# Attention turned in tiles of two by two, two of its copies on VectorE, the second query among the scores, six dense experts ahead of the slots

## The chip, the cores and the metric

The kernel runs on one core of a Trainium2 chip. The metric is device time in microseconds (us) of one execution. The profile gives one execution: its span (from the first to the last instruction), the engines' work in it, and the clock that TensorE was granted (1.00 is 2.4 GHz, 0.50 is 1.2 GHz).

## What is computed

One transformer layer on 1024 tokens of width 128: cross-attention on 6404 context rows with one head and a key mask, then a mixture of 8 experts of which each token takes 2.

```python
x = x + xattn(layernorm(x), ctx, mask)          # residual
x = x + ffn(layernorm(x))                       # residual

def xattn(query, key_value, key_mask):
    Q, K, V = query @ Wq + bq, key_value @ Wk + bk, key_value @ Wv + bv
    scores = where(key_mask, Q @ K.T / sqrt(128), -1e9)
    return softmax(scores) @ V @ Wo + bo

def ffn(x):                                     # T = 1024, E = 8, inner width 256
    scores = softmax(x @ gate_w.T)              # 4 groups of 2 experts, 2 best groups,
    topk_ids, topk_w = grouped_topk(scores)     # then the 2 best experts, weights normalised
    combine = zeros((T, E)).at[arange(T)[:, None], topk_ids].add(topk_w)
    gate, up = split(einsum('th,eih->tei', x, w13))
    return einsum('tei,ehi->th', silu(gate) * up * combine[:, :, None], w2)
```

With the inputs here only the last context rows, no more than 1280, are attended to, so a loop over blocks of 1280 keys runs once.

## The kernel before

Tokens lie in 8 tiles of 128, keys of a block in 10 tiles. Every engine has its program written out by hand, and each executes its own in that order; semaphores tie them together. Products that need full precision are made of three products of a high and a low part (`product`, L974 to L976).

**Scores.** For each token tile i, `scores(i, n)` makes three pieces (512, 512 and 256 keys) in PSUM. VectorE's `score_low(i)` (L698) adds the mask, takes the extreme and writes `prob`; ScalarE's `exponent(i)` (L500) makes the exponentials. The first four tiles alternate between two groups of three banks, low_banks and high_banks; tiles 4 to 7 all use low_banks, so tile i + 1 waits until tile i has been reduced. The query comes in halves: `query(0)` for tiles 0 to 3, `query(1)` for 4 to 7, each followed by `query_high` on ScalarE (L505) and `query_low` on VectorE (L684).

**Turning and values.** The tokens are in three sets, tiles 0 to 3, 4 and 5, 6 and 7. `STEPS` lists 20 steps. In `turn(n)` (L1024) TensorE transposes four tiles of `prob` into one of two banks (mid_banks); a copy brings the bank into the ring `p_t` (`turned(n)`, L496, always on ScalarE); `values(n)` (L1033) multiplies it by the keys into the bank of its set. Set 0 turns its four token tiles of one key tile at each step, sets 1 and 2 two token tiles of two key tiles. In TensorE's loop over n, the scores of tiles 4 to 7 are spread among the first ten steps: two pieces after steps 1, 3, 5 and 7, the third after the next turn.

**After attention.** For each set: `value_copy` on ScalarE, `output(s)` on TensorE, `attended(s)` (L812) and `squares(s)` on VectorE (the residual and the statistics of the second norm), `root_offset` on GpSimd (L374 to L381), `raw(s)` and `gates(s)` on TensorE (the gate's logits), `route(s)` on VectorE (the choice of two experts), `ranks(s)` on TensorE and `places(s)` on VectorE (L746 to L753), which says where each row goes. VectorE's `ahead` and `lead` are the parts of `route`.

**Experts.** Set 1 is dense: all eight experts are computed for its two tiles (`gate_product`, `up_product`, `down_product`, L1185). The other six tiles are routed: GpSimd scatters each row twice into the DRAM buffer slots_d (L450, 12 scatters), which had been blanked by one large DMA after the weights were split; GpSimd does the splitting (L425, L427) during attention. SyncE then fetches 19 slot tiles, and TensorE runs gate, up and down for each (L1213, L1228, L1240). GpSimd scatters each result into inner_d (L477), SyncE and ScalarE fetch it back into `inner_n` (it lies in `p_t`), and VectorE adds (L965, L966). `SOONER` dense experts come before the slots: ScalarE weighs their output, GpSimd sums it (L473). The others come behind the slots, weighed and summed by VectorE (L909). The output is written in three parts.

Of the kernel before, what the change touches and what calls it, by code (L numbers as in the profile page):

```python
# [14 lines left out]
P = 128  # L15
HALF = 512
BT = 10
# [6 lines left out]
SETS = ((0, 4), (4, 6), (6, 8))  # L24
SOONER = 5
CUTS = (0, 4, 11, 19)
# [27 lines left out]
def xattn_ffn(nc, x, mask_c, mask_r, ctx_t, ctx_n, weights, cols, bo, w13_t, w2_t, out):  # L54
# [19 lines left out]
    with ExitStack() as ctx:  # L74
# [58 lines left out]
        def ring(n, width):  # L133
# [66 lines left out]
                      "q_ps q_hi q_lo k_ps k_hi k_lo bias_ok s_ps shift_ok moved_ok alpha_ok share_in "  # L200
                      "prob_ok t_ps t_ok pv o_ok o_ps x1_ok norm2_var norm2_rstd "
                      "norm2_x raw_ps raw_ok xn_ps xt2_hi xt2_lo logit_ps gap_b gap_ok "
# [12 lines left out]
         q_ps, q_hi, q_lo, k_ps, k_hi, k_lo, bias_ok, s_ps, shift_ok, moved_ok, alpha_ok, share_in,  # L215
         prob_ok, t_ps, t_ok, pv, o_ok, o_ps, x1_ok, norm2_var, norm2_rstd,
         norm2_x, raw_ps, raw_ok, xn_ps, xt2_hi, xt2_lo, logit_ps, gap_b, gap_ok,
# [10 lines left out]
        SET_BANK = (5, 6, 7)  # L228
        TURN_BANK, QUERY_BANK, WVO_BANK, NORMED_BANK, RANK_BANK = (3, 4), (5, 0), 4, 2, 5
        Y_BANK = (4, 6)  # L230
        SLOT_BANK, PROD_BANK, INNER_BANK = (5, 7), (2, 3), (4, 6)

        def size(s):
            return SETS[s][1] - SETS[s][0]

        STEPS = [(s, kt, min(HT // size(s), BT - kt)) for s in range(3) for kt in range(0, BT, HT // size(s))]
        LAST = [sum(s <= n for s, _, _ in STEPS) for n in range(3)]
        PLACES = ((0, 2), (2, D0), (D1, NT))
        BACK = ((0, 2), (2, D0), (D0, AT))
# [5 lines left out]
        def p_bank(n):  # L245

            return bank[3 + n % 2]

        def half(t, h):
# [30 lines left out]
        def read_blocks(eng, register):  # L280
            eng.wait_ge(bounds_ok, 1)
            value = eng.value_load(bounds[0:1, 0:1], min_val=1, max_val=BLOCKS)
            eng.reg_alu(register, value, 0, ALU.add)
# [197 lines left out]
        def _(act):  # L481
# [8 lines left out]
            def turned(n):  # L490
                s, kt, kts = STEPS[n]
                wide = kts * size(s) * P
                act.wait_ge(t_ps, n + 1)
                if n >= RING_P:
                    act.wait_ge(pv, n - RING_P + 1)
                s_.activation(p_t[:, n % RING_P, 0:wide], p_bank(n)[:, 0:wide], ACT.Copy).then_inc(t_ok, 1)  # L496

            def exponent(i):
                act.wait_ge(shift_ok, i + 1)
                s_.activation(prob[:, i, :], prob[:, i, :], ACT.Exp, scale=-1.0, bias=shift[:, i:i + 1],  # L500
                              accum_out=part[:, i:i + 1]).then_inc(prob_ok, 1)

            def query_high(h):
                act.wait_ge(q_ps, h + 1)
                s_.activation(half(q_p[0], h), bank[QUERY_BANK[h]], ACT.Identity, bias=bq_c).then_inc(q_hi, 1)  # L505
# [37 lines left out]
            with act.Fori(0, register) as b:  # L543
# [16 lines left out]
                exponent(0)  # L560
                read_blocks(act, register)
                exponent(1)
                exponent(2)
                exponent(3)
                query_high(1)
                for n in range(LAST[2]):
                    turned(n)
                    if n == 1:
                        alphas(0)
                    if n in (3, 5, 7, 9):  # L570
                        exponent(HT + n // 2 - 1)
                    if n == LAST[0]:
                        alphas(1)
                        s_.activation(warm_a[:, :], zeros_b[0:1, 0:1], ACT.Silu)
                    if n == LAST[0] + 1:
                        value_copy(0)
                    if n == LAST[0] + 3:
                        raw(0)
                    if LAST[0] + 5 <= n < LAST[0] + 5 + size(0):
                        norm_apply(n - LAST[0] - 5)  # L580
                    if n == LAST[1] + 1:
                        value_copy(1)
                    if n == LAST[1] + 3:
                        raw(1)
# [85 lines left out]
        def _(dve):  # L670
# [30 lines left out]
            LEADS = (0, 1, 2)  # L701

            def small(s, at):
                return bank[SET_BANK[s]][:, at:at + size(s) * E].rearrange("p (t n) -> p t n", n=E)
# [52 lines left out]
            with dve.Fori(0, register) as b:  # L757
# [57 lines left out]
                def squares(s):  # L815
                    dve.wait_ge(x1_ok, SETS[s][1])
                    norm_stats(chain, x1, those(s), norm2_var)

                for i in range(HT):
                    score_low(i)  # L820
                    if i == 0:
                        read_blocks(dve, register)
                moving(0)
                query_low(1)
                score_low(4)
# [8 lines left out]
                dve.wait_ge(later_ok, 8)  # L834
                route(0)
                attended(1)
                squares(1)
                places(0)
                dve.wait_ge(xt2_hi, 1)
                v.tensor_tensor(columns(xt_p[1], 1), bank[NORMED_BANK][:, 0:DENSE * P], f(columns(xt_p[0], 1)),  # L840
                                ALU.subtract).then_inc(xt2_lo, 1)
                dve.wait_ge(logit_ps, 2)
                ahead(1)
                lead(1)
                dve.wait_ge(norm2_rstd, 3)
                v.tensor_tensor(gap[:, D0:D1], gap[:, D0:D1], rstd[:, D0:D1], ALU.mult).then_inc(gap_b, 1)
                attended(2)

# [62 lines left out]

            squares(2)
            gated(0)
# [55 lines left out]
        def _(pe):  # L969
# [27 lines left out]
            def query(h):  # L997
                pe.wait_ge(xt_ok, h + 1)
                if h:
                    pe.wait_ge(shift_ok, HT - 1)  # L1000
                mm(bank[QUERY_BANK[h]], wq, half(xt, h), start=True, stop=True).then_inc(q_ps, 1)
# [14 lines left out]
            def turn(n):  # L1016

                s, kt, kts = STEPS[n]
                pe.wait_ge(prob_ok, SETS[s][1])
                if n > 1:  # L1020
                    pe.wait_ge(t_ok, n - 1)
                for k in range(kts):
                    for i in range(size(s)):
                        last = nc.tensor.transpose(tile(p_bank(n), k * size(s) + i),  # L1024
                                                   tile(prob[:, SETS[s][0] + i, :], kt + k), ident[:, :])
                last.then_inc(t_ps, 1)

            def values(n):
                s, kt, kts = STEPS[n]
                wide = size(s) * P  # L1030
                pe.wait_ge(t_ok, n + 1)
                for k in range(kts):
                    last = mm(bank[SET_BANK[s]][:, 0:wide], keys_n[:, kt + k, :],  # L1033
                              p_t[:, n % RING_P, k * wide:(k + 1) * wide], start=kt + k == 0, stop=kt + k == BT - 1,
                              skip_group_check=True)
                last.then_inc(pv, 1)
# [55 lines left out]
            with pe.Fori(0, register) as b:  # L1092
# [20 lines left out]
                for i in range(HT):  # L1113
                    for n in range(3):
                        scores(i, n)
                    if i == 0:
                        normed_first(1)
                query(1)
                pe.wait_ge(n_in, 16)
# [193 lines left out]
```

## Time and profile before

| | us |
|---|---|
| median of 3 runs | 127.83 (126.37 to 128.96) |
| the profiled execution | 128.22 |
| its span | 126.4 |
| TensorE busy | 110.0 (87%), granted clock 0.948 on average |
| VectorE, ScalarE, GpSimd busy | 70.4, 63.7, 69.9 |
| chain that ended last, by engine | TensorE 62%, GpSimd 10%, ScalarE 7%, VectorE 7% |

The page gives shares over the whole span. The stages are to be told apart by time: projections and the first scores up to 21 us, attention to 65, dense experts and scatters to 79, slots from 82 to 114, the last experts and the sums to the end. A row of a timeline gives the start, the length, the engine, the line and the operation; in square brackets stands the idle time before it and what ended it. In the chain of work that ended last each piece is what set the time just then.

### The profile page before, as it was taken

How to read it: one execution, taken by the hardware profiler on the slowest of the kernel's cores; microseconds unless marked ns; L12 is line 12 of the kernel's file. 1: busy time of each engine (PE TensorE's matmuls, PEld its weight loads, DVE VectorE, ACT ScalarE, POOL GpSimd, SP SyncE). 2: the span in 40 equal slices, each digit the busy share in tenths (PEclk: the TensorE clock that was granted, in tenths of full speed). 3: DMA queues.
4: the chain of work that ended last, by engine and by line, in shares of the span. 5: the costliest groups of instructions: out<-in, count | busy, mean ns of one | idle time of the engine just before them, and what ended most of it. 6: DMA issues, size and time to landing. Idle time of an engine off the chain costs nothing.

```text
span 126.4 us, 2332 instructions
## 1 busy us (share of the span) xinstructions
PE 110.0 (87%) x656; PEld 87.4 (69%) x656; DVE 70.4 (56%) x239; ACT 63.7 (50%) x154; POOL 69.9 (55%) x102
## 2 busy tenths in 40 slices
PE   6589999299999998999978989199999999979930
PEld 2154686286776667878958889188888888869920
DVE  0683778717814522575278897017675576633682
ACT  0414868744466496487733645146555665433100
POOL 7487337999992009310678787620566666676000
PEclk9967999859999999999999999958999999999995
DMA  3933980000019999993011021255511111111443
GB/s 112 313 109 63 435 373 0 0 5 3 0 27 315 270 149 205 198 156 53 0 42 63 21 68 42 64 126 129 127 48 42 44 51 58 42 42 61 128 169 125
DMA packets 13804, 13.52 MB, mean 107 GB/s; under 512 B 1392, under 2 KB 12016, under 8 KB 13664
## 3 DMA queue, kind: packets, MB, share of 16 engines
q1 hardware_dynamic: 11792, 10.33, 34.1%
q0 software_dynamic: 992, 2.05, 4.9%
q10 hardware_dynamic: 1008, 1.00, 2.3%
q8 instruction: 6, 0.10, 0.3%
q14 instruction: 6, 0.05, 0.1%
HBM read 7.54 MB, written 5.83 MB: 106 GB/s over the span
## 4 chain that ended last, share of the span: by engine, by line
PE 62%; POOL 10%; ACT 7%; DVE 7%; issue 6%; DMA 3%; PEldq 2%; SPq 0%; PEld 0%; DVEq 0%; POOLq 0%
PE low_banks L974 8%; POOL slots_d L450 8%; PE low_banks L975 7%; PE low_banks L976 7%; PE high_banks L1033 7%; PE mid_banks L1024 6%; PE mid_banks L1240 3%; PE high_banks L1240 3%; PE low_banks L995 2%; PEldq L287 2%; PE high_banks L1213 2%; ACT prob L500 2%; ACT p_t L496 2%; DMA slots_d<-row,place_i 2%; PE low_banks L1228 2%
## 5 line engine op out<-in xcount | busy, mean ns | idle before, releaser
L477 POOL DMA_INDIRECT inner_d<-prob,target_i x19 | 18.2, 959 | 13.1 <-issue 7.4
L1033 PE MATMUL high_banks<-p_t,keys_n 128*128 128x256 f32 (+1 forms) x60 | 20.6, 452 | 0.0
L496 ACT ACTIVATE p_t<-mid_banks 128x512 f32<-128x512 f32 x20 | 11.9, 594 | 12.7 <-PE mid_banks L1024 12.7
L1024 PEld LDWEIGHTS mid_banks<-ident,prob 128*128 128x128 f32 x80 | 10.3, 149 | 7.5 <-issue 6.7
L698 DVE CUSTOM_DVE_ANT_0 prob<-low_banks,key_bias 128x1280 f32<-128x1280 f32 x6 | 8.9, 1491 | 10.7 <-PE low_banks L976 10.7
L1024 PE MATMUL mid_banks<-ident,prob 128*128 128x128 f32 x80 | 12.7, 287 | 2.2 <-ACT prob L500 2.2
L450 POOL DMA_INDIRECT slots_d<-row,place_i x12 | 11.9, 992 | 4.1 <-issue 2.9
L927 DVE TENSOR_TENSOR prob<-prob,low_banks 128x256 f32<-128x256 f32 x19 | 8.0, 421 | 9.9 <-ACT prob L634 9.8
L634 ACT ACTIVATE prob<-low_banks 128x256 f32<-128x256 f32 x19 | 7.3, 384 | 11.6 <-PE low_banks L976 11.5
L500 ACT ACTIVATE prob<-prob,shift 128x1280 f32<-128x1280 f32 x8 | 10.9, 1360 | 1.9 <-DVE shift L698 1.9
L427 POOL TENSOR_TENSOR w_p_lo<-w_f,w_p_hi 128x512 fp32r<-128x512 f32 x8 | 10.2, 1278 | 0.6
L1033 PEld LDWEIGHTS high_banks<-p_t,keys_n 128*128 128x128 f32 x60 | 9.9, 190 | 0.5
L595 ACT ACTIVATE prob<-low_banks 128x512 f32<-128x512 f32 x8 | 4.8, 595 | 9.9 <-PE low_banks L976 9.9
L974 PE MATMUL low_banks<-w_p_hi,q_p_hi 128*128 x19 | 9.7, 510 | 0.0
L374 POOL TENSOR_TENSOR rstd<-var,neg_half 128x4 f32<-128x4 f32 (+1 forms) x5 | 4.6, 915 | 8.2 <-DVE var L680 8.1
L974 PE MATMUL low_banks<-k_p_hi,q_p_hi 128*128 128x512 f32 (+1 forms) x18 | 8.8, 487 | 0.0
L932 DVE TENSOR_TENSOR q_p_lo<-high_banks,q_p_hi 128x128 fp32r<-128x128 f32 x19 | 5.4, 285 | 5.0 <-ACT q_p_hi L622 5.0
L975 PE MATMUL low_banks<-w_p_lo,q_p_hi 128*128 x19 | 7.9, 418 | 0.0
L976 PE MATMUL low_banks<-w_p_hi,q_p_lo 128*128 x19 | 7.8, 412 | 0.0
L1213 PE MATMUL high_banks<-ident,prob 128*128 128x128 f32 x19 | 5.5, 290 | 2.6 <-DMA prob<-slots_d 2.6
L974 PE MATMUL low_banks<-q_p_hi,w_p_hi 128*128 128x256 f32 x24 | 7.4, 309 | 0.0
L436 POOL TENSOR_TENSOR base<-x_b,new_share 128x512 f32<-128x512 f32 x2 | 2.1, 1041 | 8.5 <-DVE new_share L804 8.5
(200 smaller groups left out, 286.4 us busy)
## 6 DMA issues: line engine op xcount, KB each, us to landing
slots_d<-blank SPq DMA_DIRECT2D x1, 3185.0 KB, 23.2
w_f<-in_w_t SPq DMA_DIRECT2D x1, 2048.0 KB, 8.9
prob<-slots_d SPq DMA_DIRECT2D x19, 65.0 KB, 2.0
w_f<-in_w_t SPq DMA_DIRECT2D x1, 1024.0 KB, 6.7
keys_n<-in_ctx_n SPq DMA_DIRECT2D x1, 640.0 KB, 4.4
keys_t<-in_ctx_t SPq DMA_DIRECT2D x2, 256.0 KB, 4.3
p_t<-inner_d SPq DMA_DIRECT2D x2, 256.0 KB, 3.6
out<-x SPq DMA_DIRECT2D x3, 128.0 KB, 1.9
```

The lines of the kernel that those rows point to most:

```text
L427: g.tensor_tensor(w_p[1][:, e, :], w_f[:, e, :], f(w_p[0][:, e, :]), ALU.subtract).then_inc(w_lo, 1)
L450: g.indirect_dma_start(slots_d, bass.IndirectOffsetOnAxis(ap=place_i[:, k, t:t + 1], axis=0), row[:, k, t, :], None).then_inc(rows_sent, 16)
L477: g.indirect_dma_start(inner_d, bass.IndirectOffsetOnAxis(ap=target_i[:, j:j + 1], axis=0), inner[:, j, :], None).then_inc(inner_sent, 16)
L496: s_.activation(p_t[:, n % RING_P, 0:wide], p_bank(n)[:, 0:wide], ACT.Copy).then_inc(t_ok, 1)
L500: s_.activation(prob[:, i, :], prob[:, i, :], ACT.Exp, scale=-1.0, bias=shift[:, i:i + 1], accum_out=part[:, i:i + 1]).then_inc(prob_ok, 1)
L698: v.tensor_tensor_reduce(prob[:, i, :], score_banks(i)[:, 0:KB], key_bias[:, :], -SCALE, HIGHEST, ALU.add, ALU.min, shift[:, i:i + 1]).the ...
L974: mm(out, lhs[0], rhs[0], start=start, stop=False, **grouped)
L975: mm(out, lhs[0], rhs[1], start=False, stop=False, **grouped)
L976: return mm(out, lhs[1], rhs[0], start=False, stop=stop, **grouped)
L1024: last = nc.tensor.transpose(tile(p_bank(n), k * size(s) + i), tile(prob[:, SETS[s][0] + i, :], kt + k), ident[:, :])
L1033: last = mm(bank[SET_BANK[s]][:, 0:wide], keys_n[:, kt + k, :], p_t[:, n % RING_P, k * wide:(k + 1) * wide], start=kt + k == 0, stop=kt + ...
L1213: nc.tensor.transpose(bank[SLOT_BANK[j % 2]][:, 0:P], slots[:, j, 0:P], ident[:, :]).then_inc(slot_ps, 1)
```

## The change

- `STEPS` is now made of pairs: each step turns two token tiles of two key tiles. Set 0 has five steps for tiles 0 and 1, then five for tiles 2 and 3. A step waits for the exponents of its own pair, no longer for those of the whole set. A value step of set 0 is two products of 256 columns in place of one of 512.
- The copies of steps 1 and 2 are made by VectorE (after `score_low(3)`, before `moving(0)`), with a semaphore of their own; ScalarE copies the others.
- `query(1)` is made after the scores of token tile 1, into a bank of mid_banks, which turning step 0 then waits for. Its high part is made before exponent 1, its low part after `score_low(1)`. Exponents 2 and 3 come after ScalarE's copy of step 0, `alphas(0)` after step 3.
- `places(0)` comes before `attended(1)`; `attended(2)` and `squares(2)` come before `lead(1)`.
- `SOONER` is 6 in place of 5.

```diff
-SOONER = 5
+SOONER = 6
-        STEPS = [(s, kt, min(HT // size(s), BT - kt)) for s in range(3) for kt in range(0, BT, HT // size(s))]
+        PAIRS = [(s, t) for s in range(3) for t in range(SETS[s][0], SETS[s][1], 2)]
+        STEPS = [(s, t, kt) for s, t in PAIRS for kt in range(0, BT, 2)]
         LAST = [sum(s <= n for s, _, _ in STEPS) for n in range(3)]
+        DVE_STEPS = (1, 2)
+        def copied(eng, n):
+            taken = sum(step <= n for step in DVE_STEPS)
+            eng.wait_ge(t_ok, n + 1 - taken)
+            if taken:
+                eng.wait_ge(t_dve, taken)
@@ ScalarE
                 exponent(0)
                 read_blocks(act, register)
+                query_high(1)
                 exponent(1)
-                exponent(2)
-                exponent(3)
-                query_high(1)
                 for n in range(LAST[2]):
-                    turned(n)
-                    if n == 1:
+                    if n not in DVE_STEPS:
+                        turned(n)
+                    if n == 0:
+                        exponent(2)
+                        exponent(3)
+                    if n == 3:
                         alphas(0)
@@ VectorE
+            def turned(n):
+                dve.wait_ge(t_ps, n + 1)
+                v.tensor_copy(p_t[:, n % RING_P, :], p_bank(n)).then_inc(t_dve, 1)
-                for i in range(HT):
-                    score_low(i)
-                    if i == 0:
-                        read_blocks(dve, register)
+                score_low(0)
+                read_blocks(dve, register)
+                score_low(1)
+                query_low(1)
+                score_low(2)
+                score_low(3)
+                for n in DVE_STEPS:
+                    turned(n)
                 moving(0)
-                query_low(1)
                 score_low(4)
...
                 route(0)
+                places(0)
                 attended(1)
                 squares(1)
-                places(0)
...
                 ahead(1)
+                attended(2)
+                squares(2)
                 lead(1)
...
-                attended(2)
...
-            squares(2)
             gated(0)
@@ TensorE
             def query(h):
                 pe.wait_ge(xt_ok, h + 1)
-                if h:
-                    pe.wait_ge(shift_ok, HT - 1)
             def turn(n):
-                pe.wait_ge(prob_ok, SETS[s][1])
+                pe.wait_ge(prob_ok, t + 2)
+                if n == 0:
+                    pe.wait_ge(q_lo, 2)
                 if n > 1:
-                    pe.wait_ge(t_ok, n - 1)
+                    copied(pe, n - 2)
             def values(n):
-                pe.wait_ge(t_ok, n + 1)
+                copied(pe, n)
+                if n == 0:
+                    pe.wait_ge(shift_ok, HT)
                         scores(i, n)
                     if i == 0:
                         normed_first(1)
-                query(1)
+                    if i == 1:
+                        query(1)
```

## Rows read from the trace of the kernel before

**Rows 1.** Windows: stretch, length; busy PE, PEld, DVE, ACT, POOL; granted clock; DMA share, GB/s

```profile
59.64:61.08 1.44, 1.44 (x11) 1.31 (x10) 1.26 (x9) 1.44 (x5) 1.09 (x3) 1.00 0.00 0
75.81:78.14 2.33, 2.33 (x23) 2.33 (x22) 1.67 (x6) 1.12 (x5) 1.72 (x3) 1.00 0.17 57
24.40:28.00 3.60, 3.56 (x13) 3.21 (x14) 0.75 (x1) 1.76 (x4) 3.52 (x4) 0.53 0.02 5
22.20:24.40 2.20, 0.00 (x0) 0.00 (x0) 2.01 (x4) 1.80 (x5) 2.04 (x4) 1.00 0.00 0
82.60:86.00 3.40, 3.40 (x13) 2.75 (x12) 1.12 (x4) 1.35 (x5) 0.64 (x1) 0.50 0.56 126
65.00:66.80 1.80, 1.01 (x9) 0.80 (x7) 1.61 (x8) 0.60 (x1) 1.50 (x2) 1.00 0.22 74
```

**Rows 2.** Timeline of TensorE at the first slots

```profile
81.84 0.33 PE L1213 MATMUL high_banks<-ident,prob 128*128 128x128 f32 x1 [2.65 <-DMA prob<-slots_d]
...
86.36 0.48 PE L974 MATMUL low_banks<-w_p_hi,q_p_hi 128*128 x1
```

**Rows 3.** Timeline of TensorE from the second query to the first turns

```profile
21.11 1.08 PE L1001 MATMUL low_banks<-xt,w_all 128*128 128x512 f32 x2
24.44 1.87 PE L1024 MATMUL mid_banks<-ident,prob 128*128 128x128 f32 x8 [2.25 <-ACT prob L500]
```

**Rows 4.** The chain that ended last, in attention: start, length, what

```profile
31.46 0.23 PE low_banks L974
...
32.85 0.44 PE mid_banks L1024 x4
33.64 0.86 PE high_banks L1033 x2
...
58.03 0.87 PE high_banks L1033 x4
```

**Rows 5.** Timeline of GpSimd around the scatters into slots_d

```profile
60.92 0.25 POOL L381 TENSOR_SCALAR offset<-leaning 128x2 f32<-128x2 f32 x1
62.05 1.26 POOL L450 DMA_INDIRECT slots_d<-row,place_i  x1 [0.89 <-ACT xn L517]
...
77.59 0.96 POOL L450 DMA_INDIRECT slots_d<-row,place_i  x1 [0.30 <-issue]
```

**Rows 6.** Timeline of ScalarE at exponent 1

```profile
19.24 1.37 ACT L500 ACTIVATE prob<-prob,shift 128x1280 f32<-128x1280 f32 x1 [0.90 <-DVE shift L698]
```

**Rows 7.** Timeline of VectorE: reduction 3, `moving(0)`, `attended(1)`, `gated(0)`, the first sum

```profile
21.31 1.49 DVE L698 CUSTOM_DVE_ANT_0 prob<-high_banks,key_bias 128x1280 f32<-128x1280 f32 x1 [0.36 <-PE high_banks L976]
...
22.84 0.88 DVE L792 TENSOR_TENSOR moved<-shift,least 128x4 f32<-128x4 f32 x1
23.75 0.52 DVE L793 COPY least<-shift 128x4 f32<-128x4 f32 x1
...
58.13 0.61 DVE L812 SCALAR_TENSOR_TENSOR x<-high_banks,inv,base 128x128 f32<-128x128 f32 x2 [1.62 <-PE high_banks L1043]
...
68.10 0.69 DVE L897 TENSOR_TENSOR prob<-prob,low_banks 128x512 f32<-128x512 f32 x1 [0.30 <-PE low_banks L976]
...
121.58 0.41 DVE L965 TENSOR_TENSOR x<-x,p_t 128x256 f32<-128x256 f32 x1
```

**Rows 8.** Timeline of GpSimd's splitting of the weights

```profile
22.43 1.27 POOL L427 TENSOR_TENSOR w_p_lo<-w_f,w_p_hi 128x512 fp32r<-128x512 f32 x1
...
26.23 1.28 POOL L427 TENSOR_TENSOR w_p_lo<-w_f,w_p_hi 128x512 fp32r<-128x512 f32 x1
```

**Rows 9.** Timeline of SyncE: the blanking of slots_d, the fetch of the results

```profile
35.94 0.65 SPq L319 DMA_DIRECT2D slots_d<-blank  x1
...
117.46 1.19 SPq L340 DMA_DIRECT2D p_t<-inner_d  x2
```

**Rows 10.** DMA issues on the page: count, KB of one, median us to landing

```profile
slots_d<-blank SPq DMA_DIRECT2D x1, 3185.0 KB, 23.2
...
p_t<-inner_d SPq DMA_DIRECT2D x2, 256.0 KB, 3.6
```

More of the change, by code:

```diff
@@ L200, in xattn_ffn @@
                       "q_ps q_hi q_lo k_ps k_hi k_lo bias_ok s_ps shift_ok moved_ok alpha_ok share_in "
-                      "prob_ok t_ps t_ok pv o_ok o_ps x1_ok norm2_var norm2_rstd "
+                      "prob_ok t_ps t_ok t_dve pv o_ok o_ps x1_ok norm2_var norm2_rstd "
                       "norm2_x raw_ps raw_ok xn_ps xt2_hi xt2_lo logit_ps gap_b gap_ok "
@@ L215, in xattn_ffn @@
          q_ps, q_hi, q_lo, k_ps, k_hi, k_lo, bias_ok, s_ps, shift_ok, moved_ok, alpha_ok, share_in,
-         prob_ok, t_ps, t_ok, pv, o_ok, o_ps, x1_ok, norm2_var, norm2_rstd,
+         prob_ok, t_ps, t_ok, t_dve, pv, o_ok, o_ps, x1_ok, norm2_var, norm2_rstd,
          norm2_x, raw_ps, raw_ok, xn_ps, xt2_hi, xt2_lo, logit_ps, gap_b, gap_ok,
@@ L228, in xattn_ffn @@
         SET_BANK = (5, 6, 7)
-        TURN_BANK, QUERY_BANK, WVO_BANK, NORMED_BANK, RANK_BANK = (3, 4), (5, 0), 4, 2, 5
+        TURN_BANK, QUERY_BANK, WVO_BANK, NORMED_BANK, RANK_BANK = (3, 4), (5, 3), 4, 2, 5
         Y_BANK = (4, 6)
@@ L490, in turned @@
             def turned(n):
-                s, kt, kts = STEPS[n]
-                wide = kts * size(s) * P
                 act.wait_ge(t_ps, n + 1)
@@ L495, in turned @@
                     act.wait_ge(pv, n - RING_P + 1)
-                s_.activation(p_t[:, n % RING_P, 0:wide], p_bank(n)[:, 0:wide], ACT.Copy).then_inc(t_ok, 1)
+                s_.activation(p_t[:, n % RING_P, :], p_bank(n), ACT.Copy).then_inc(t_ok, 1)
             def exponent(i):
@@ L1016, in turn @@
             def turn(n):
-                s, kt, kts = STEPS[n]
-                pe.wait_ge(prob_ok, SETS[s][1])
+                s, t, kt = STEPS[n]
+                pe.wait_ge(prob_ok, t + 2)
+                if n == 0:
+                    pe.wait_ge(q_lo, 2)
                 if n > 1:
-                    pe.wait_ge(t_ok, n - 1)
[L1022 to L1025, printed above, removed]
+                    copied(pe, n - 2)
+                for k in range(2):
+                    for i in range(2):
+                        last = nc.tensor.transpose(tile(p_bank(n), 2 * k + i), tile(prob[:, t + i, :], kt + k), ident[:, :])
                 last.then_inc(t_ps, 1)
             def values(n):
-                s, kt, kts = STEPS[n]
-                wide = size(s) * P
-                pe.wait_ge(t_ok, n + 1)
-                for k in range(kts):
-                    last = mm(bank[SET_BANK[s]][:, 0:wide], keys_n[:, kt + k, :],
-                              p_t[:, n % RING_P, k * wide:(k + 1) * wide], start=kt + k == 0, stop=kt + k == BT - 1,
+                s, t, kt = STEPS[n]
+                at = (t - SETS[s][0]) * P
+                copied(pe, n)
+                if n == 0:
+                    pe.wait_ge(shift_ok, HT)
+                for k in range(2):
+                    last = mm(bank[SET_BANK[s]][:, at:at + 2 * P], keys_n[:, kt + k, :],
+                              p_t[:, n % RING_P, 2 * k * P:2 * (k + 1) * P], start=kt + k == 0, stop=kt + k == BT - 1,
                               skip_group_check=True)
```

## The prediction

> **What bounds the kernel now.** I read the page first. TensorE is busy for 87% of the span and the chain that ended last is TensorE's for 62% of it; the largest other part is GpSimd's (10%), of which the scatters into slots_d are 8%. So time is won in two ways: by closing a hole in TensorE's work, or by moving a stretch where TensorE waits for GpSimd. Then I read the windows for busy time and granted clock [rows 1]. Two holes are to be seen. From 22.2 to 24.4 TensorE does nothing, at full clock, and then it works from 24.4 to 28.0 at a granted 0.53, which is the lower level (1.2 GHz). The second comes before the slots: TensorE starts again at 81.84 after 2.65 us of idle time [rows 2] and has a granted 0.50 from 82.6 to 86.0 [rows 1]. Next I read each hole in TensorE's timeline. The first ends with the fourth exponent: turning step 0 needs all four token tiles, and starts at 24.44 after 2.25 us [rows 3]. The second ends with the landing of the first slot tile.
>
> Between the holes TensorE is the limit in attention. The chain shows one score round: six pieces of a score tile from 31.46 to 32.85, a turning step of 0.44 and the last three pieces up to 33.64, then 0.86 of values [rows 4]. The routed rows are paced by GpSimd: twelve scatters with one pass over the norms among them, from 62.05 to 77.59 and 0.96 more [rows 5].
>
> **The query and the first turns.** The second query goes from behind the four first score tiles to between the second and the third. Its two halves take 1.08 as shown, about 1.0 of issue [rows 3]. Today the scores end at 21.11; they will end at about 22.1. The high part of the query goes ahead of the second exponent on ScalarE, where 0.90 us are idle before 19.24 [rows 6], so that exponent keeps its place. TensorE needs only exponents 0 and 1 for step 0, both done by about 20.7, and the query's low part, done before. So it goes on without a hole. From 22.1: two turns of 0.44 give 22.97; six score pieces of 0.23 (1.39) give 24.36; a turn and three pieces (0.79) give 25.15; values, turn, values (0.86, 0.44, 0.86) give 27.31. That is where the next score tile (tile 5) can begin, against 31.46 today: 4.15 us, of which 2.25 is the hole, the rest the low clock less small gaps.
>
> **Smaller tiles in the turning.** Set 0 has ten steps before and ten after, each with four transposes. A value step becomes two products of 256 columns instead of one of 512. Four halves of 256 take 0.87 in the chain, the two halves of 512 take 0.86 [rows 4]: I price the ten steps at 0.1 in all. Neither a gain nor a loss above that is left, because sets 1 and 2 already run in this form. The extra weight loads lie under the products.
>
> **VectorE's copies.** This is the term that takes something back. Score tile 5 must wait until VectorE has reduced tile 4. VectorE starts a reduction about 0.2 after the scores end and spends 1.5 on it (21.31, next work at 22.84) [rows 7], so the fourth is done at 22.3 + 1.55 = 23.85. Now two copies of 512 columns stand there. No such copy is in the trace; the nearest row is a product of 512 columns with one operand in PSUM, 0.69 [rows 7]. The bounds are 0.6 and, if GpSimd holds it up for a long instruction, 1.9. I take 0.69, since the reductions out of PSUM run beside the same GpSimd work unstretched (1.49). Copy 1 ends at 24.55; copy 2 must await step 2 (24.36 + 0.44 and about 0.15) and ends at about 25.65. Then comes `moving(0)`, two instructions of four columns. They took 0.88 and 0.52 [rows 7], and the first ended at 23.72, just after GpSimd's 22.43 + 1.27 [rows 8]: they waited for GpSimd. The same will happen again. The subtraction comes free when GpSimd's cast ends at 26.2; the copy then runs into GpSimd's next, 26.23 to 27.51 [rows 8]. Tile 4's reduction runs from 27.55 to 29.1, and TensorE, ready at 27.31, stands 1.75 us. If the copy slips in before 26.23, the reduction ends at 27.95 and the stall is 0.6; with no wait at all it would be about 0.2. I take the longer one, as both instructions were held in the trace.
>
> The Trainium skill (SBUF — State Buffer, "two separate sides") says that VectorE and GpSimd share a pair of ports under an exclusive lock for a whole instruction, taken by VectorE for two SBUF inputs or a 2-port mode; VectorE: DVE Perf Modes, "Why PSUM operands drop a tier", says that an operand in PSUM rules that mode out. By these rules `moving(0)` is held, as its rows show, and the two new copies are not; no row here shows such a copy.
>
> Gain at the start of score tile 5: 4.15 - 1.75 - 0.1 = 2.3 us. ScalarE's exponents 2 and 3 now stand behind its copy of step 0 and end near 26.1; they are wanted for step 5, after 31, so they cost nothing. `sums(0)` with GpSimd's holds takes about 2.4 on VectorE, to 31.4, and tile 5's scores end at about 31.4 too: no new wait, but no slack. From there to 57 the order on TensorE is as before, and the 2.3 is carried.
>
> **Places ahead of the second set.** `places(0)` is nine instructions in 1.44 us from 59.64 [rows 1]. It goes to about 56.95 on today's clock, so it ends at 58.4 and `attended(1)`, which starts at 58.13 [rows 7], comes 0.3 later. What hangs on that: the norm of set 1, whose offset GpSimd computes at 60.92 before it can leave the loop; scatters start at 62.05 [rows 5]. Early places therefore release nothing, and the scatters start at 62.05 - 2.3 + 0.3 = 60.05. The bounds are 0.3 of loss and, if places were what they waited for, 0.6 of gain. The blanking of slots_d, issued at 35.94 and landed 23.2 later [rows 9, 10], is done at 59.15 and its start (behind GpSimd's splitting of the weights) doesn't move: just early enough, but it caps this gain at 2.85. `attended(2)` and `squares(2)` ahead of `lead(1)` end about 0.8 earlier and the raw turn with them, in place of a TensorE wait in 65.0 to 66.8 [rows 1]; but the choice of set 2 still comes after `lead(1)` on VectorE, and six scatters stand ahead of its norm on GpSimd. I count 0.
>
> **Six experts ahead.** A dense expert is 2.33 us of TensorE (75.81 to 78.14) [rows 1]. The slot tiles arrive at 81.84 - 2.0 = 79.85. The five experts end at today's 79.04 - 2.3 = 76.75, one more makes 79.05, and 0.8 us of hole are left of 2.65. After such a gap (65.0 to 66.8, with 0.8 idle) the clock was 1.00 [rows 1]. So the slots begin at full clock. Today the third slot product starts 86.36 - 81.84 = 4.52 after the first turn [rows 2]. At full clock: turn, the down product of expert 5 and the second turn 1.1, product 0.8, wait for ScalarE's weighing (0.6) and the second high part 0.5, product 0.8, turns 0.3: 3.5. Gain 1.0; bounds 0.5 and 1.2. The seventeen that follow keep their pace. Gain there: 2.0 + 1.0 = 3.0. GpSimd's sixth sum ends near 82, four us before its first scatter of slot results.
>
> **The end.** With one expert less behind the slots TensorE and VectorE finish at 121.66 - 3.0 - 2.33 = 116.3. But the rows of slot results are fetched from 117.46 on and land about 3.6 later, at 121.1, while the first sum starts at 121.58 [rows 7, 9, 10]. The fetch moves by 3.0 to 118.1, and the sum follows it: 3.4 gained, not 5.3. The end is now set by GpSimd's scatters and the fetch.
>
> Sum: 2.3 - 0.3 + 1.0 + 0.4 = 3.4 us. The profiled execution took 128.22 with a span of 126.4; it becomes 124.8. The median of the runs shown is 0.4 lower, 127.83, so I forecast 124.4.
>
> **The rivals.**
> 1. No second hold: `moving(0)` slips through, the stall is 0.6 or less. Attention gains 3.45 to 3.9, but the scatters are capped by the blanking at 2.85 instead of 2.0: 0.85 more, 123.5. For it: the gap before GpSimd's next start is of the same size as VectorE's own step. Against: both instructions were held before. 0.23.
> 2. The clock falls in the new stall. It fell after 2.2 us of idle time and not after 0.8; 1.75 lies between, nearer the first. Against: around this stall TensorE is fully busy. Price: what the low stretch 24.4 to 28.0 costs, some 1.7 us: 126.1. 0.18.
> 3. The slots start no better than today (the extra expert meets a late slot or the clock is low all the same): the terms 1.0 and 0.4 go, 125.8. 0.10.
> 4. The other side: the granted clock falls at the new stall and stays low through attention. Each us at 1.2 GHz costs half a us where TensorE is the limit; it decides from 6.8 us on (3.4 / 0.5), and 12 us of it, up to set 1, would cost 6: 130.4. Both low stretches in the trace last under 4 us in full work, which speaks against it. 0.05.
>
> **How the numbers follow.** My forecast has 0.44. Within 2% (2.6 us, about what a measurement of this kernel can tell from no change) begins at 125.3. Faster: nearly all of the forecast and rival 1, a little of 3: 0.66. Same: rivals 2 and 3 and the rest of the forecast: 0.28. Slower: 0.06. The range goes from below rival 1 with the better bounds (0.6 at the scatters, 0.2 at the slots) to rival 2 with the worse slot bound: 122.7 to 126.6.
>
> **What would show it.** TensorE has no hole at 22; the granted clock is 1.00 from 22 to 27. The copies take 0.6 to 0.7 each. A stall of 0.6 or 1.75 stands before score tile 5, released by VectorE's reduction. The scatters start near 60.0. TensorE waits about 0.8 for the first slot and has the full clock behind it. The first sum waits for the fetched rows, not for an expert. I am wrong if score tile 5 starts after 30, if the clock is low anywhere in 27 to 41, or if the sum is still released by the last expert.

## The result and the profile after

The changed kernel takes 125.55 us in the median of 20 runs (124.94 to 126.73), the kernel before 127.84 in 20 (126.13 to 129.79). The ratio is 0.989, with an interval of 0.985 to 0.993. The kernel before spreads over 3.7 us and the ratio takes the undisturbed, lower part of its runs, so it shows less than the medians do (0.982, 2.3 us). By either number the kernel is faster, by less than the 3.4 us that were forecast, and the gain stays inside the 2% of which the prediction speaks (0.28 on that). The profiled execution took 126.46, with a span of 124.7 against 126.4.

The page of the changed kernel: span, TensorE's busy time and its granted clock, and the chain that ended last.

```profile
span 124.7 us, 2394 instructions
PE 108.8 (87%) x676; PEld 89.6 (72%) x676; DVE 69.1 (55%) x239; ACT 62.9 (50%) x154; POOL 70.7 (57%) x103
PEclk9999999999999999999999999999999999999995
DMA slots_d<-blank 20%; POOL slots_d L459 8%; POOL w_p_lo L436 8%; DMA w_f<-in_w_t 7%; POOL inner_d L486 4%; DMA col<-in_cols 4%; POOL w_p_hi L434 4%; PE low_banks L990 2%; PE low_banks L992 2%; PE low_banks L991 2%; DMA slots_d<-row,place_i 2%; PE mid_banks L1258 2%; DMA inner_d<-prob,target_i 2%; PE high_banks L1203 2%; DMA prob<-slots_d 1%
```

Both stretches of low clock that the prediction names are gone. And the chain has another owner: it no longer runs through TensorE's attention but through the load of w13, GpSimd's splitting of it and then the blanking of slots_d, a transfer that alone makes 20% of the span. TensorE's timeline of the changed kernel, from the first turns to the slots:

```profile
22.91 1.03 PE L1040 MATMUL mid_banks<-ident,prob 128*128 128x128 f32 x8
...
28.26 0.50 PE L990 MATMUL low_banks<-k_p_hi,q_p_hi 128*128 128x512 f32 x1
...
45.77 1.16 PE L1060 MATMUL high_banks<-wvo,o_t 128*128 128x128 f32 x8 [0.30 <-ACT o_t L543]
...
71.39 1.16 PE L1203 MATMUL high_banks<-w_f,prob 128*128 128x128 f32 x8 [1.36 <-DVE prob L914]
...
77.07 1.16 PE L1203 MATMUL high_banks<-w_f,prob 128*128 128x128 f32 x8 [0.76 <-DVE prob L914]
...
81.62 0.33 PE L1231 MATMUL high_banks<-ident,prob 128*128 128x128 f32 x1 [1.07 <-DMA prob<-slots_d]
...
85.27 0.48 PE L990 MATMUL low_banks<-w_p_hi,q_p_hi 128*128 x1
```

The hole in front of the first turn is gone [rows 3]. Score tile 5 begins at 28.26 against 31.46 [rows 4]: 3.2 us earlier, though this execution as a whole runs late (its exponent 1 starts at 20.31, in [rows 6] at 19.24). The first slot tile is turned at 81.62 against 81.84 [rows 2]: 0.2 us earlier. The 3 us are lost between the two. GpSimd's timeline shows where:

```profile
58.22 0.23 POOL L390 TENSOR_SCALAR offset<-leaning 128x2 f32<-128x2 f32 x1
61.62 1.26 POOL L459 DMA_INDIRECT slots_d<-row,place_i  x1 [3.17 <-DMA slots_d<-blank]
...
77.25 0.96 POOL L459 DMA_INDIRECT slots_d<-row,place_i  x1 [0.30 <-issue]
```

The offset of set 1 is 2.7 us earlier than in [rows 5], the first scatter only 0.43: GpSimd stands 3.17 us, not 0.89, and what ends it is the blanking. SyncE's timeline with its issue, its wait for it, and the page's row for it:

```profile
36.41 0.64 SPq L328 DMA_DIRECT2D slots_d<-blank  x1
```

```profile
SPq L333 <- DMA slots_d<-blank: 24.3, 1, 24.3
```

```profile
slots_d<-blank SPq DMA_DIRECT2D x1, 3185.0 KB, 24.9
```

Issued 0.5 us later than in [rows 9] and landing 24.9 us behind its issue where [rows 10] has 23.2, it is done at 61.3.

### The profile page after: what moved, and what is told of

The parts are those of the page before. It is cut to its first block, busy times and chain, and to the rows that moved or that the text cites. A ratio compares the mean times of both kernels' runs of the same rounds, so it can differ in the third digit from the quotient of the medians.

```text
span 124.7 us, 2394 instructions
## 1 busy us (share of the span) xinstructions
PE 108.8 (87%) x676; PEld 89.6 (72%) x676; DVE 69.1 (55%) x239; ACT 62.9 (50%) x154; POOL 70.7 (57%) x103
## 4 chain that ended last, share of the span: by engine, by line
DMA 36%; POOL 25%; PE 17%; issue 10%; DVE 4%; ACT 2%; ACTq 1%; SPq 1%; POOLq 1%; DVEq 0%
DMA slots_d<-blank 20%; POOL slots_d L459 8%; POOL w_p_lo L436 8%; DMA w_f<-in_w_t 7%; POOL inner_d L486 4%; DMA col<-in_cols 4%; POOL w_p_hi L434 4%; PE low_banks L990 2%; PE low_banks L992 2%; PE low_banks L991 2%; DMA slots_d<-row,place_i 2%; PE mid_banks L1258 2%; DMA inner_d<-prob,target_i 2%; PE high_banks L1203 2%; DMA prob<-slots_d 1%
## 5 line engine op out<-in xcount | busy, mean ns | idle before, releaser
L1050 PE MATMUL high_banks<-p_t,keys_n 128*128 128x256 f32 x80 | 20.6, 381 | 0.0
L503 ACT ACTIVATE p_t<-mid_banks 128x512 f32<-128x512 f32 x18 | 10.7, 593 | 11.2 <-PE mid_banks L1040 11.2
L1050 PEld LDWEIGHTS high_banks<-p_t,keys_n 128*128 128x128 f32 x80 | 13.7, 191 | 1.0
L1040 PE MATMUL mid_banks<-ident,prob 128*128 128x128 f32 x80 | 11.9, 274 | 0.0
L1040 PEld LDWEIGHTS mid_banks<-ident,prob 128*128 128x128 f32 x80 | 9.7, 142 | 1.4
L990 PE MATMUL low_banks<-w_p_hi,q_p_hi 128*128 x19 | 9.1, 480 | 0.3 <-DVE q_p_lo L948 0.3
L990 PE MATMUL low_banks<-k_p_hi,q_p_hi 128*128 128x512 f32 (+1 forms) x18 | 7.9, 441 | 0.0
L1203 PE MATMUL high_banks<-w_f,prob 128*128 128x128 f32 x32 | 4.5, 285 | 3.8 <-DVE prob L914 3.8
L524 ACT ACTIVATE row<-x,offset,rstd 128x128 f32<-128x128 f32 x12 | 5.1, 483 | 4.5 <-POOL offset L390 4.5
## 6 DMA issues: line engine op xcount, KB each, us to landing
slots_d<-blank SPq DMA_DIRECT2D x1, 3185.0 KB, 24.9
```

The source lines that it names most:

```text
L503: s_.activation(p_t[:, n % RING_P, :], p_bank(n), ACT.Copy).then_inc(t_ok, 1)
L990: mm(out, lhs[0], rhs[0], start=start, stop=False, **grouped)
L1040: last = nc.tensor.transpose(tile(p_bank(n), 2 * k + i), tile(prob[:, t + i, :], kt + k), ident[:, :])
L1050: last = mm(bank[SET_BANK[s]][:, at:at + 2 * P], keys_n[:, kt + k, :], p_t[:, n % RING_P, 2 * k * P:2 * (k + 1) * P], start=kt + k == 0, s ...
```

## The experiments

In all short diffs `+` is against the changed kernel, unless said otherwise. Times are medians.

**The blanking earlier: e1, e2, e3.** The blanking moves behind the load of w13; e2 does the same to the kernel before; e3 only swaps it with the load of w2.

```diff
 sp.dma_start(w_f[:, :, :], w13_t).then_inc(w_in, 16)
+sp.wait_ge(blank_ok, 1)
+sp.dma_start(slots_d..., blank...).then_inc(blank_in, 16)      # e1, e2
 read_blocks(sp, register)
 sp.wait_ge(w_lo, E)
+sp.wait_ge(blank_ok, 1)
+sp.dma_start(slots_d..., blank...).then_inc(blank_in, 16)      # e3
 sp.dma_start(w2, w2_t).then_inc(w2_in, 16)
-sp.wait_ge(blank_ok, 1)
-sp.dma_start(slots_d..., blank...).then_inc(blank_in, 16)
```

> The changed kernel with the blanking of slots_d issued right behind the load of w13 (at about 12 us) in place of behind w2 (36.4). Theory 1 (the blanking's landing at 61.4 holds the scatters back): the first scatter starts about 0.9 us behind the offset of set 1, near 59.3 on the changed kernel's clock, 2.3 us earlier; set 2's norm on GpSimd, the combining weights and the slots follow, the TensorE idle time of 1.36 before the second down product shrinks; ratio to before 0.970 to 0.975. Theory 2 (the scatters wait for leaving the loop or for the places): first scatter within 0.3 us of 61.6, ratio 0.989 as it is. Theory 3 (the early blanking only collides with the load of w13): GpSimd's splitting starts later than 20.2 and part of the gain goes.

> The kernel before with the same early blanking and nothing else. Theory 1: before, the blanking landed at 59.2 and the scatters started at 62.05, so it wasn't waited for: ratio 1.00 (0.995 to 1.005), the 0.89 us between the offset and the first scatter stay. Theory 2 (the blanking already held the kernel before): scatters up to 0.9 us earlier, ratio 0.993 or less.

> The changed kernel with the blanking issued at the same 35.7 us but ahead of w2 and not behind it: a smaller dose of the same. Theory 1: it lands 3 to 6 us earlier, at 55 to 58, the scatters are released and the ratio is the same as with the early blanking, 0.970 to 0.976. Theory 2: 0.989 as it is.

e1: 124.01, ratio 0.979 (0.973 to 0.986). e2: 0.999 (0.995 to 1.003). e3: 123.56, ratio 0.977 (0.972 to 0.983). GpSimd's first scatter in e1, then in e3, and e3's blanking on the page:

```profile
59.17 1.26 POOL L459 DMA_INDIRECT slots_d<-row,place_i  x1 [0.90 <-ACT xn L524]
```

```profile
58.56 1.26 POOL L459 DMA_INDIRECT slots_d<-row,place_i  x1 [0.91 <-ACT xn L524]
```

```profile
slots_d<-blank SPq DMA_DIRECT2D x1, 3185.0 KB, 19.9
```

The 3.17 shrink to 0.90, as in the kernel before (the profile puts this rest down to ScalarE's `xn`; no run takes it apart). There, nothing is to be had (e2): the blanking wasn't waited for. Ahead of w2 the same 3185 KB land in 19.9 us, against 22.0 to 24.9 behind w2's 1024 KB (the spread comes under e4). The load of w13 beside e1's early blanking lands in 9.3 us, against 8.6 in the changed kernel, but in e11, whose blanking is late, it takes 9.3 too: no effect of the early blanking on it is shown.

**The size of the blanking: e10.** Twelve row groups more, behind the buffer, which nobody reads.

```diff
-slots_d = nc.dram_tensor("slots_d", (SLOTS + P, ROW), F32).ap()
+slots_d = nc.dram_tensor("slots_d", (SLOTS + 13 * P, ROW), F32).ap()
-             blank[:, :].unsqueeze(1).to_broadcast([P, SLOTS // P + 1, ROW])
+             blank[:, :].unsqueeze(1).to_broadcast([P, SLOTS // P + 13, ROW])
```

> The changed kernel with a blanking that is a quarter larger (61 row groups instead of 49, the twelve more lie behind the buffer and nobody reads them). Theory 1 (the landing is what the scatters wait for): by the rate of the blanking (3185 KB in 22 to 25 us) it lands 5 to 6 us later, the first scatter starts 5 to 6 us later, and so does the first slot tile; TensorE's hole ahead of it grows and the clock falls: 5 to 7 us above the changed kernel. Theory 2 (the landing isn't waited for): no more than 1 us above it.

> The changed kernel itself, beside the next three on one chip. Theory: the blanking lands anywhere from 22 to 25 us behind its issue and the first scatter starts right behind it, when it comes later than 0.9 us behind the offset: median 1 to 2 us above the kernel with the blanking ahead of w2.

e10: 129.60, ratio 1.014 (1.008 to 1.020); the changed kernel beside it (e9): 125.29, ratio 0.984 (0.978 to 0.991). GpSimd's first scatter and the page's row in e9:

```profile
59.55 1.26 POOL L459 DMA_INDIRECT slots_d<-row,place_i  x1 [2.55 <-DMA slots_d<-blank]
```

```profile
slots_d<-blank SPq DMA_DIRECT2D x1, 3185.0 KB, 24.1
```

GpSimd's first scatter, TensorE's second down product and the page's row in e10:

```profile
64.70 1.26 POOL L459 DMA_INDIRECT slots_d<-row,place_i  x1 [6.55 <-DMA slots_d<-blank]
```

```profile
74.50 2.08 PE L1203 MATMUL high_banks<-w_f,prob 128*128 128x128 f32 x8 [4.75 <-DVE prob L914]
```

```profile
slots_d<-blank SPq DMA_DIRECT2D x1, 3965.0 KB, 28.3
```

The transfer takes 4.2 us longer to land than in e9 and the kernel takes 4.3 us more in the medians, 3.8 by the ratios. The landing is on the path, about one for one. In the two profiles the difference is larger: e10's blanking was also issued 0.95 us later, its first scatter starts 5.2 us later, and the execution took 5.8 us more. My 5 to 7 us missed the medians. The wait that grew isn't the one I named: TensorE has no hole ahead of the first slot, but stands 4.75 us ahead of the second down product, and behind it the granted clock is 0.50 up to 80 (the product of eight takes 2.08, not 1.16).

**Attention alone: e4.** Five experts and VectorE's old order.

> Only the attention part of the change (pairs, two copies on VectorE, the query among the scores); five experts ahead and VectorE's order behind the first set as before. Theory 1: attention gains about 3 us, the scatters start at 61.5 whatever comes before, so 0.5 us or less arrives at the slots, and TensorE's hole ahead of the slots grows to about 5 us: ratio 0.994 to 1.000. Theory 2 (the gain is carried to the end): 0.975 to 0.98.

126.28, ratio 0.989 (0.980 to 0.999). My theory missed here. In its profile the blanking landed after 22.0 us, just in time for the scatters, and TensorE's hole ahead of the slots is 2.92, not 5:

```profile
59.91 1.26 POOL L459 DMA_INDIRECT slots_d<-row,place_i  x1 [0.89 <-ACT xn L524]
```

```profile
slots_d<-blank SPq DMA_DIRECT2D x1, 3185.0 KB, 22.0
```

So the cap isn't a fixed time. In the seven profiles with the order w2, blanking (49 groups) the landing is 22.0 (e4), 23.2, 23.9 (e11), 24.1, 24.2 (e8), 24.8 and 24.9 us behind the issue. e4's own time isn't explained by it: the execution with this landing took 126.28, near e15 and e5 (125.88 and 126.25, below), which also have five experts and a landing in time. What sets two of its runs, at 124.6 and 124.7, apart from the other four, at 126.3 to 127.3, stays open.

**Five experts or six: e5, e8, e15, e11.** e5 is e1 with five, e8 the changed kernel with five, e15 is e3 with five, e11 the kernel before with six (`SOONER` alone).

> The changed kernel with the early blanking and five experts ahead of the slots, not six. Theory (the sixth expert fills TensorE's hole and keeps the clock): the hole ahead of the first slot is 2.6 us or more and not 0.8, the clock falls to 0.50 behind it, the third slot product starts 4.5 us behind the first turn and not 3.6, one expert more stands behind the slots and the last sum waits for it again: 1.4 us above the early blanking with six, ratio to before 0.986 to 0.992. Rival (the hole is worth nothing since GpSimd paces the end): as with six, 0.979.

> The changed kernel with five experts ahead and the blanking where it is. Theory: the late blanking makes the hole ahead of the slots 3 to 5 us, the clock falls behind it; ratio 0.992 to 0.998, against 0.989 with six. Rival (with the scatters capped the sixth expert gives nothing): 0.989.

> The kernel before with six experts ahead of the slots and nothing else. Theory: the hole of 2.65 us takes the 2.33 us of an expert, the clock stays at 1.00 behind it, the third slot product comes 1.0 us earlier, and at the end the first sum waits for the fetch: 1.4 us less than before, ratio 0.985 to 0.992. Rival (the sixth expert only pays with the other parts): 0.997 or more.

e5: 126.25, ratio 0.987 (0.979 to 0.994), beside 123.64 and 123.60 of its neighbours with six (e6, e7, below). e8: 127.31, ratio 0.988 (0.980 to 0.995). Its profile has the forecast hole, 3.25 us ahead of the slots:

```profile
80.53 0.47 PE L1231 MATMUL high_banks<-ident,prob 128*128 128x128 f32 x1 [3.25 <-DMA prob<-slots_d]
```

But the ratio is not the 0.992 to 0.998 of my theory, it is that of the rival, and as good as the changed kernel's own (0.989, and 0.986 in e16). With the late landing, that the sixth expert gains anything is seen only in the medians (127.31, and 125.54 for the changed kernel on the same chip, e16). e11: 127.22 beside 127.80, ratio 0.996 (0.992 to 1.001). TensorE at the first turn and the third product of the slots, in e5 and in e11:

```profile
78.99 0.33 PE L1231 MATMUL high_banks<-ident,prob 128*128 128x128 f32 x1 [3.81 <-DMA prob<-slots_d]
...
83.52 0.60 PE L990 MATMUL low_banks<-w_p_hi,q_p_hi 128*128 x1
```

```profile
81.87 0.33 PE L1213 MATMUL high_banks<-ident,prob 128*128 128x128 f32 x1 [0.41 <-DMA prob<-slots_d]
...
85.50 0.48 PE L974 MATMUL low_banks<-w_p_hi,q_p_hi 128*128 x1
```

With five the hole is there and the third product comes 4.53 behind the first turn; with six 3.63, as forecast. In the kernel before this arrives with 0.6 us in the medians, less than the 1.4 expected, and its interval reaches no change.

**All on one chip: e13 to e16.** e13 is e3 again, e14 is e13 with all copies on ScalarE (`DVE_STEPS = ()`), e15 is e13 with five experts, e16 the changed kernel.

> The changed kernel with the blanking ahead of w2, now beside the changed kernel itself on one chip. Theory: where nothing waits for the landing, the scatters start 0.9 us behind the offset; 1.2 to 2.2 us below the changed kernel in the median. Rival (the early blanking gives under 0.5 us; what was seen was the chip): no difference.

> The same with all twenty copies on ScalarE. By the run before with the early blanking (copies on ScalarE as fast): within 0.5 us of the kernel with the blanking ahead of w2. Rival (VectorE's copies are worth something): 0.7 us or more above it.

> The same (copies on VectorE) with five experts ahead, not six. Theory: 1.5 to 2.7 us above the one with six: a hole near 3.5 us ahead of the slots, low clock behind it, the last sum waits for an expert. Rival (the sixth expert gives no more than the 0.5 us it gave the kernel before): 0.5 us.

> The changed kernel itself, beside the three. Theory: the first scatter right behind the landing of the blanking, 1 to 2.5 us later than GpSimd was ready; median 125.3 to 125.6.

| | median | range | ratio to before |
|---|---|---|---|
| e13 | 123.98 | 122.9 to 124.3 | 0.976 (0.970 to 0.983) |
| e14, no copies on VectorE | 124.04 | 122.6 to 125.2 | 0.972 (0.963 to 0.981) |
| e15, five experts | 125.88 | 125.0 to 127.3 | 0.995 (0.989 to 1.000) |
| e16, the changed kernel | 125.54 | 123.9 to 126.0 | 0.986 (0.975 to 0.996) |

e13 against e16: the late landing costs 1.6 us in the medians, 1.2 by the ratios, whose intervals overlap; on another chip e3 and e1 are 1.7 and 1.3 us below e9. e15 against e13: here the sixth expert is worth 1.9 us. In e16 GpSimd waits again:

```profile
60.30 1.26 POOL L459 DMA_INDIRECT slots_d<-row,place_i  x1 [3.23 <-DMA slots_d<-blank]
```

**VectorE's copies and order: e7, e14, e6.** e7 is e1 with all copies on ScalarE, e6 is e1 with VectorE's old order.

> The changed kernel with the early blanking, all twenty copies on ScalarE. Theory: the copy of step 1 comes behind exponents 2 and 3 on ScalarE, 2.7 us later than on VectorE, and turning step 3 and values 1 wait for it: a stall of TensorE near 2 us by 28, at least 1 us of it left at the end, ratio 0.985 to 0.992. Rival (VectorE's copies only hold up the reduction of tile 4 and gain nothing): ratio as with the early blanking or less, 0.979 or below.

> The changed kernel with the early blanking and VectorE's old order behind the first set (places(0) behind squares(1); attended(2) and squares(2) behind lead(1)). Theory: scatters 0.3 us earlier, TensorE waits 0.8 us again for the raw tiles of set 2; the whole within 0.5 us of the early blanking alone, ratio 0.975 to 0.983. Rival (the order is what makes the scatters and the combining weights early): 1 us or more slower, 0.987 or more.

e7: 123.60, ratio 0.961 (0.954 to 0.968), e6: 123.64, ratio 0.965 (0.958 to 0.972), side by side; the kernel before was at 128.10 beside them, so I compare the two with each other. And e14 equals e13. The copies on VectorE gain nothing, against my expectation for e7. They only move a stall. Without them turning step 3 waits for ScalarE's copy (TensorE in e14, the first fence); with them score tile 5 waits for VectorE (e16, the second).

```profile
26.59 0.63 PE L1040 MATMUL mid_banks<-ident,prob 128*128 128x128 f32 x4 [0.48 <-ACT p_t L503]
```

```profile
26.88 0.50 PE L990 MATMUL low_banks<-k_p_hi,q_p_hi 128*128 128x512 f32 x1 [0.61 <-DVE shift L707]
```

ScalarE's copy of step 1 does come late, behind exponents 2 and 3, but TensorE has the scores of tile 4 and the first values to do before it wants it: only 0.5 us of the delay reaches it. The new order behind set 1 costs and gains nothing that these runs can tell: no run has the new order beside e6 with all else equal on its chip, and e1, on another, is at 124.01.

**The pairs: e12.** e3, but step 0 waits for all four exponents again, and ScalarE makes exponents 2 and 3 first (the diff is against e3).

```diff
                 if n == 0:
                     pe.wait_ge(q_lo, 2)
+                    pe.wait_ge(prob_ok, HT)
...
                 exponent(1)
+                exponent(2)
+                exponent(3)
                 for n in range(LAST[2]):
-                    if n == 0:
-                        exponent(2)
-                        exponent(3)
```

> The changed kernel with the blanking ahead of w2, but turning step 0 waits for all four exponents again, and ScalarE makes exponents 2 and 3 before its first copy. Theory: TensorE's hole at 22 is back, 2.5 to 3.5 us long, with the low clock behind it, and the 3 us of attention are gone: 2.5 to 3.5 us above the kernel with the blanking ahead of w2 alone (123.56), ratio 0.995 to 1.005. Rival (the gain in attention comes from the query's place or the copies): less than 1 us above it.

129.20, ratio 1.005 (0.998 to 1.012). The hole is back:

```profile
24.38 1.07 PE L1040 MATMUL mid_banks<-ident,prob 128*128 128x128 f32 x8 [3.17 <-ACT prob L507]
```

Its twelve runs fall into two groups, three from 126.9 to 127.4 and nine from 129.0 to 129.7. The profiled one is of the lower group, and this group is 3.6 us above e3's median, just over the 2.5 to 3.5 expected; the 5.6 us between the medians carry 2 us of the upper group, whose executions weren't profiled. Not all of the 3.6 is the hole: VectorE's copies now come later, the second instruction of `moving(0)` takes 1.18, and TensorE stands 0.94 ahead of score tile 5, where e3 has 0.24.

## Why the prediction was right and wrong

**The first turns: right, and undersized.** TensorE has no hole and the full clock. The windows of the changed kernel (columns as in [rows 1]):

```profile
22.00:27.00 5.00, 5.00 (x34) 4.42 (x33) 4.13 (x9) 3.28 (x5) 4.76 (x7) 1.00 0.01 3
27.00:31.00 4.00, 4.00 (x24) 3.22 (x23) 3.12 (x8) 2.75 (x5) 3.84 (x5) 1.00 0.01 2
```

The gain at score tile 5 is 3.2 us, not 2.3, although this execution runs late; e3 and e13, with the same attention, begin the tile at 27.47 and 27.90. e12 shows that the pairs carry it.

**The stall: mechanism right, size wrong.** VectorE's copies took 0.68 and 0.69 (0.69 forecast), then `moving(0)` went through:

```profile
24.53 0.68 DVE L714 COPY p_t<-mid_banks 128x512 f32<-128x512 f32 x1
25.80 0.69 DVE L714 COPY p_t<-mid_banks 128x512 f32<-128x512 f32 x1 [0.59 <-PE mid_banks L1040]
26.41 0.19 DVE L805 TENSOR_TENSOR moved<-shift,least 128x4 f32<-128x4 f32 x1
26.64 0.17 DVE L806 COPY least<-shift 128x4 f32<-128x4 f32 x1
```

I took 1.75 us for the stall, by placing GpSimd's instructions where they stood before. They start with the landing of w13 and shift from execution to execution. The changed kernel's own profile has no stall, which is rival 1. In the others with the copies and the pairs it was 0.2 to 1.1 (0.23 in e13, 0.50 in e6, 0.61 in e16, 1.10 in e1). Both instructions can be held, as I had said: they take 0.48 and 0.53 in e16, 0.96 and 0.53 in e1, and even then the stall isn't 1.75.

**The step that failed: the start of the scatters.** "The blanking of slots_d ... is done at 59.15 and its start doesn't move: just early enough, but it caps this gain at 2.85." I took one landing, 23.2 us, as a constant, and let the cap count only for rival 1. It varies from 22.0 to 24.9. A start at 60.05 needs it within some 23.8 of its issue (35.94, and 0.3 from landing to scatter), and in five of the seven profiles it takes longer. The scatters started at 61.62, not 60.05. Price: 1.6 us in the medians (e13 against e16); e10 confirms that the landing counts about one for one. Rival 1 with its cap was therefore right in both halves of its mechanism and wrong in its price: the cap doesn't leave 2.85, it left 0.43.

A second wait hangs on it that I hadn't priced. GpSimd computes the norm of set 2 behind six scatters. VectorE waits for it in `places(2)`, with the combining weights and `gated(1)` behind it, and ScalarE with the third expert's silu. VectorE and ScalarE in the changed kernel:

```profile
69.99 0.16 DVE L765 TENSOR_TENSOR row<-gap,rstd 128x2 f32<-128x2 f32 x1 [0.83 <-POOL rstd L383]
```

```profile
70.59 1.65 ACT L524 ACTIVATE row<-x,offset,rstd 128x128 f32<-128x128 f32 x4 [4.46 <-POOL offset L390]
```

So TensorE's second down product waits 1.36 us, and 4.75 in e10, where e1 and e3 have 0.30. This is e3:

```profile
69.53 1.16 PE L1203 MATMUL high_banks<-w_f,prob 128*128 128x128 f32 x8 [0.30 <-DVE prob L914]
```

**Six experts: right in the wait and the clock, its worth less sure.** The hole is 1.07 (0.8 forecast), the clock 1.00, the third slot product 3.65 behind the first turn (3.5 forecast). In the medians it is worth 1.9 to 2.6 us where attention has become faster and the blanking lands in time (e15, e5), but in the kernel before only 0.6 (e11), and with the late landing the ratios show nothing (e8).

**The end: right.** The fetch and the first sum in the changed kernel, SyncE and VectorE:

```profile
116.35 0.81 SPq L349 DMA_DIRECT2D p_t<-inner_d  x2
```

```profile
119.92 0.41 DVE L981 TENSOR_TENSOR x<-x,p_t 128x256 f32<-128x256 f32 x1
```

3.57 us lie between them, against 4.12 in [rows 7, 9]: the sum waits for the fetched rows and no longer for an expert.

**The sum again.** Forecast 3.4. Up to the offset of set 1 the profile gives 2.7 for 2.0, 0.7 more; the landing takes 1.6 back: 2.5, against 2.3 between the medians. The clock never fell in the stall (rivals 2 and 4), and the slots started at full clock (against rival 3). With the landing out of the way the kernel comes near the forecast: e13 is 4.3 us below the kernel before in the medians of the runs beside it, and some 3.1 by its ratio of 0.976. e1, e3, e6, e7 and e14 lie within 0.5 us of its median.

**What I measured against.** One more term was taken from one execution. The profiled kernel before has a mean granted clock of 0.948, and I counted its low stretches in full: most of what the 4.15 hold besides the hole, and the 1.0 at the slots. Beside the experiments the kernel before ran 68 times. In 30 of these the mean clock was 0.970 or more, with a median of 126.7 us; in the other 38 it was 0.965 or less, with a median of 128.4. Against the first kind there is less low clock to win back, and this fits the 0.989 beside the 0.982 of the medians. No execution of the first kind was profiled, so which stretch is missing there, and how much of the shortfall is owed to it, stays open.

## What to carry to other kernels

When a stage is pulled forward, list every wait of the next stage whose release doesn't move with it, here a DMA issued long ago, and give its slack with its spread over executions; a slack of 0.9 us on a transfer of 23 us is none. A cap found while pricing a rival belongs in the main sum as well. Where two small instructions of one engine are held by another, ask what sets the phase of the holder before pricing the hold at its full length.

## What the hardware showed

- A large write lands with a spread of 3 us: the same 3185 KB took 22.0 to 24.9 us behind the same 1024 KB, 19.9 to 22.3 ahead of them (e3, e12 to e15), and 25.6 to 29.2 beside the load of w13 (e1, e2, e5, e6, e7).
- An idle stretch of TensorE doesn't always bring the low clock. In the kernel before, 2.25 us of hole are followed by a granted 0.53 [rows 1, 3]. In e12 the hole is 3.17 us and the clock stays at 1.00:

```profile
22.00:24.00 2.00, 0.00 (x0) 0.00 (x0) 0.74 (x2) 1.72 (x3) 1.92 (x3) 1.00 0.00 0
24.00:26.00 2.00, 1.62 (x12) 1.52 (x13) 0.52 (x1) 0.83 (x3) 1.90 (x3) 1.00 0.00 0
```

  The mean clock of e12's lower group is 0.987 to 0.988, of its upper group, 2 us slower, 0.954 to 0.974. That the low clock stands behind the hole in the upper group fits, but only one of e12's executions was profiled, of the lower group, so it isn't shown.
- A low clock needn't cost time. The kernel before has a third low stretch, 0.52 from 7.5 to 11, which the changed kernel's profile lacks. It isn't the change that took it away: e3, e6, e7, e8 and e14 have it. e3's six runs take 123.39 to 124.06 us with a mean clock of 0.965 to 0.966 (three) and 123.41 to 123.72 with 0.978 to 0.990 (three). The clock by slices of the span, before and in e3:

```profile
PEclk9967999859999999999999999958999999999995
```

```profile
PEclk9977999999999999999999999999999999999965
```

- VectorE's copy of 512 columns out of PSUM took 0.68 to 0.69 us beside GpSimd's long instructions and was never held, while `moving(0)` with its operands in SBUF was (e16). The Trainium skill (VectorE: DVE Perf Modes, "Why PSUM operands drop a tier") says that an operand in PSUM rules out the mode with two ports; these rows agree.
